# Softmax denominators of a cross attention: 128 of 512 columns of one addition move from VectorE to GpSimd

## The chip, the cores and the metric

The kernel runs on one core of a Trainium2 chip. A core has TensorE for matrix products, VectorE, ScalarE and GpSimd for elementwise work, SyncE that issues the transfers, an on-chip memory of 128 partitions, and a smaller one (PSUM) into which TensorE writes. Each engine runs its own list of instructions in order, and the lists wait for one another on semaphores. The metric is the time of one execution on the device in microseconds (us).

## The reference

One Perceiver-like block on 512 tokens of width 512, in float32: a cross attention to the 512 tokens themselves and to 8192 context tokens (8 heads of 64), an attention through a small latent, and two layers of local attention with a feed-forward network. The change touches only the cross attention:

```python
k = jnp.concatenate([k1, k2], axis=1)
v = jnp.concatenate([v1, v2], axis=1)
sim = jnp.einsum('bihd,bjhd->bhij', q1, k) * scale
attn = jax.nn.softmax(sim, axis=-1)
out = jnp.einsum('bhij,bjhd->bihd', attn, v)
```

Here `i` runs over 512 queries and `j` over 8704 keys.

## The kernel before

The kernel works in two passes over the keys. Pass one (0 to about 560 us) projects keys and values in 17 chunks of 512 keys and stores them in device memory. Pass two (about 565 to 1147 us) is the cross attention itself: for each of 8 heads it goes over the 17 chunks. Then come the output product, the latent attention and the two local layers.

A chunk in pass two is four key tiles of 128 keys, taken as two pairs: `j = 0` is tiles 0 and 1, `j = 1` is tiles 2 and 3. A pair lies in a PSUM buffer `SP[k]` of 128 x 2 x 512 (keys by tiles by queries), of which there are three, used in turn. For each pair:

- TensorE computes the scores (`cross_scores`, L598 and L599), and a chunk later the products with the values (`cross_values`, L610 and L611).
- ScalarE takes the exponential twice (`cross_probs`): L958 writes a rounded high part into `PHR[:, k]`, L959 the full value back into `SP[k]`. Ahead of `j = 0` it waits for `den_last >= g - 1`, where `g` counts chunks over all heads: GpSimd must have finished the chunk two before.
- VectorE (`cross_lo`) subtracts the high part from the full value (L1239, into `PLR[:, k]`), and then adds the full value to an accumulator `DA` for the softmax denominators: both tiles of `j = 0` (L1248, 1024 columns), and the first tile of `j = 1`, the third of the chunk (L1250, 512 columns). That addition frees the PSUM buffer (`s_free`), for which TensorE waits three pairs later.
- GpSimd cannot be given `SP[k]`, so it adds the fourth tile from its parts into its own accumulator `DP`: high part (L1520), then low part (L1523), each instruction waiting for the one ahead. L1523 also waits for VectorE's low part (`pl_done`); its end is `den_last`. In chunk 0 of a head one instruction (L1515) writes high plus low. In chunk 1 of the next head `den_total` (L1534, L1537) adds up the three accumulators of the head before.

Between the chunks VectorE has a few more instructions per head: `take_out` in chunk 1 (L1258), the inverse of the denominators in chunk 14 (L1263 and L1132), the scaling in chunk 16 (L1272). Every engine goes through heads and chunks by `over_head`: chunks 0 and 1 (0 to 2 in head 0) written out, a loop of 4 x 3 chunks, and the rest written out. The order on each engine is the order of the code; nothing is scheduled.

Of the kernel before, what the change touches and what calls it, by code (L numbers as in the profile page):

```python
# [9 lines left out]
ALU = mybir.AluOpType  # L10
AX_X = mybir.AxisListType.X

P = 128
N = 512
# [32 lines left out]
APPROX = H // 2 * QT  # L47
KV = 2
BODY = 3

V_QS, V_KS, V_LG, V_LB, V_B2, V_B1A, V_B1G = 0, 64, 128, 132, 136, 140, 140 + FT
V_N = 140 + 2 * FT
# [32 lines left out]
def build(nc, x_t, ctx_t, wq1, w1, w2, wo_a, bo, wq_b, wdown, wkup, wvup, wo_b,  # L85
          wqkv, wo_c, vecs, wffn, rope, k_dram, v_dram, out_t):
    with ExitStack() as st:
        def sem(name):
            return st.enter_context(nc.semaphore(name))

        def sb(stack, name, shape, dt=F32):
            return stack.enter_context(nc.sbuf_tensor(name, shape, dt))
# [27 lines left out]
        with ExitStack() as first:  # L120
            T1 = sb(first, "k_ring", [P, BODY, CHUNK], F32R)
            T2 = sb(first, "k_one_ring", [P, BODY, CHUNK], F32R)
            V = sb(first, "v_ring", [P, BODY, NT, 2 * DH], F32R)
            with ExitStack() as project:
# [5 lines left out]
            PHR = sb(first, "p_hi_ring", [P, 3, 2, N], F32R)  # L130
            PLR = sb(first, "p_lo_ring", [P, 3, 2, N], F32R)
# [50 lines left out]
        def banks(name):  # L182
            return st.enter_context(nc.psum_tensor(name, [P, 2, N], F32))
        SP = [banks(f"scores{t}") for t in range(3)]
# [23 lines left out]

        t_in, v_in = [sem(f"t_in{r}") for r in range(BODY)], [sem(f"v_in{r}") for r in range(BODY)]
        s_ready, e_hi, e_done, pl_done = sem("s_ready"), sem("e_hi"), sem("e_done"), sem("pl_done")  # L210
        s_free, pv_pair, den_last = sem("s_free"), sem("pv_pair"), sem("den_last")
        ol_ready, o_out, den_sum = sem("ol_ready"), sem("o_out"), sem("den_sum")
        den_half, ds_half = sem("den_half"), sem("ds_half")

        ln_mean, ln_var, ln_root = sem("ln_mean"), sem("ln_var"), sem("ln_root")
        ln_centered, ln_squared = sem("ln_centered"), sem("ln_squared")
# [39 lines left out]
        def first_chunks(h):  # L256

            return 2 if h else BODY

        def pass_of(h, c):  # L260
            return CHUNKS * h + c

        def is_chunk(c, *numbers):
            return isinstance(c, int) and c in numbers

        def over_head(eng, step):

            for h in range(H):
                for c in range(first_chunks(h)):
                    step(h, c, pass_of(h, c), pass_of(h, c) % BODY)  # L270
                g0 = pass_of(h, first_chunks(h))
# [6 lines left out]
        def pair_slot(g, j, r):  # L278

            return (2 * r + j) % BODY  # L280
# [822 lines left out]
        def _(dve):  # L1103
            tt = nc.vector.tensor_tensor
# [125 lines left out]
            def cross_lo(h, c, g, j, r):  # L1230

                pi = 2 * g + j
                k = pair_slot(g, j, r)
                dve.wait_ge(e_done, pi + 1)
                if not (isinstance(pi, int) and pi < 3):
                    dve.wait_ge(pv_pair, pi - 2)
                if j == 0 and not (isinstance(g, int) and g < 2):
                    dve.wait_ge(den_last, g - 1)
                tt(PLR[:, k, :, :], SP[k][:], PHR[:, k, :, :], ALU.subtract).then_inc(pl_done, 1)  # L1239
                acc = DA[:, h % 2]  # L1240
                if j == 0 and is_chunk(c, 0):
                    if h >= 2:
                        dve.wait_ge(den_sum, h - 1)
                    nc.vector.tensor_copy(acc, SP[k][:]).then_inc(s_free, 1)
                    return
                dve.wait_ge(s_free, pi)
                if j == 0:
                    tt(acc, acc, SP[k][:], ALU.add).then_inc(s_free, 1)  # L1248
                else:
                    tt(acc[:, 0, :], acc[:, 0, :], SP[k][:, 0, :], ALU.add).then_inc(s_free, 1)  # L1250

            def rows_of(h):
                return slice(h % 2 * DH, (h % 2 + 1) * DH)
# [227 lines left out]
        def _(pool):  # L1481
            gt = nc.gpsimd.tensor_tensor
# [23 lines left out]
            def step(h, c, g, r):  # L1506

                k = pair_slot(g, 1, r)
                acc = DP[:, h % 2, :]
                pool.wait_ge(e_hi, 2 * g + 2)  # L1510
                if is_chunk(c, 0):
                    if h >= 2:
                        pool.wait_ge(den_sum, h - 1)
                    pool.wait_ge(pl_done, 2 * g + 2)
                    gt(acc, PHR[:, k, 1, :], PLR[:, k, 1, :], ALU.add).then_inc(den_last, 1)  # L1515
                    return
                if h and is_chunk(c, 1):
                    den_total(h - 1)
                pool.wait_ge(den_last, g)
                gt(acc, acc, PHR[:, k, 1, :], ALU.add).then_inc(den_half, 1)  # L1520
                pool.wait_ge(den_half, half_count(h, g))
                pool.wait_ge(pl_done, 2 * g + 2)
                gt(acc, acc, PLR[:, k, 1, :], ALU.add).then_inc(den_last, 1)  # L1523

            def half_count(h, g):

                return g - h

            def den_total(h):
# [7 lines left out]
                gt(DS[:], DS[:], DP[:, h % 2, :], ALU.add).then_inc(den_sum, 1)  # L1537

            over_head(pool, step)
            den_total(H - 1)  # L1540

# [43 lines left out]
            with pool.Fori(0, DEPTH) as l:  # L1585
                pool.wait_ge(vec_in, l * 16 + 16)
                for part, off in enumerate((V_QS, V_KS)):
                    hd = DH // 2
                    g = VEC[:, off:off + DH].unsqueeze(1)
# [118 lines left out]
```

## Time and profile before

| what | value |
|---|---|
| median of 3 runs | 1927.92 us |
| lowest and highest run | 1924.75 and 1930.8 us |
| the profiled execution | 1922.63 us |
| its span, first to last instruction | 1920.5 us |
| busy over the span: TensorE | 1795.5 us, 93% |
| VectorE | 1318.5 us, 69% |
| ScalarE | 945.6 us, 49% |
| GpSimd | 679.0 us, 35% |
| first and last start of L1239, VectorE's first instruction of a pair | 571.0 and 1142.3 us |

In the profile PE is TensorE, PEld its weight loads, DVE VectorE, ACT ScalarE, POOL GpSimd, SP SyncE. The busy shares are averages over stages with different limits, so the stage of the change has to be read by itself. Matmuls overlap one another in the records, so a busy TensorE is not a full one. A number behind `x` is a count. In brackets stands how long the engine was idle ahead of an instruction and which instruction ended that.

### The profile page before, as it was taken

Reading aid. Unit: us, or ns where it says so; the run is one execution under the profiler, and the core shown is the slowest. Engines: PE = TensorE matmul, PEld = TensorE weight load, DVE = VectorE, ACT = ScalarE, POOL = GpSimd, SP = SyncE. Lnnn points to the kernel's source line nnn. Section 1 sums busy time; section 2 is a strip of 40 time slices with the busy share of each in tenths; the row PEclk is TensorE's granted clock in tenths of the full one; section 3 lists DMA queues with packets and bytes.
Section 4 is the critical chain, followed back from the end, with each engine's and each line's share of the span. In section 5 each row is a group of like instructions: output and inputs, shape, how many; then the busy total and the mean of one; then the engine's idle time right before and its main releaser. Section 6 shows DMA issues by size and latency. Waiting matters only on the chain.

```text
span 1920.5 us, 25557 instructions
## 1 busy us (share of the span) xinstructions
PE 1795.5 (93%) x7170; PEld 1217.6 (63%) x7170; DVE 1318.5 (69%) x1608; ACT 945.6 (49%) x1306; POOL 679.0 (35%) x566
## 2 busy tenths in 40 slices
PE   6999999999989899999999989889979899978998
PEld 3666666666647576776676765364548578457586
DVE  3777787777869799999999982293385421476212
ACT  4222222222139799999999971462245333355232
POOL 3111111111006566656666650051034334235042
PEclk8999999999989899999999998898987899979799
DMA  4676677766555655455545430100310211110021
GB/s 175 162 178 172 172 179 174 178 173 168 138 148 165 211 161 162 153 158 160 158 154 164 151 101 4 44 1 1 128 44 1 81 54 64 52 44 1 17 84 54
DMA packets 160389, 220.24 MB, mean 115 GB/s; under 512 B 14208, under 2 KB 84224, under 8 KB 159168
## 3 DMA queue, kind: packets, MB, share of 16 engines
q1 hardware_dynamic: 160320, 219.38, 39.5%
q8 instruction: 37, 0.61, 0.1%
q14 instruction: 32, 0.26, 0.0%
HBM read 144.74 MB, written 72.35 MB: 113 GB/s over the span
## 4 chain that ended last, share of the span: by engine, by line
PE 70%; issue 14%; DVE 9%; POOL 3%; ACT 2%; DMA 2%; SPq 0%; DVEq 0%; POOLq 0%; ACTq 0%
PE out L542 19%; PE out L610 7%; PE scores L598 6%; PE out L611 6%; PE scores L599 6%; PE scores L563 5%; PE scores L674 3%; PE out L852 2%; PE scores L707 1%; PE scores L836 1%; PE scores L852 1%; DVE cross_max L1215 1%; DVE p_lo_ring L1239 1%; ACT q_hi_twice L873 1%; PE out L719 1%
## 5 line engine op out<-in xcount | busy, mean ns | idle before, releaser
L1215 DVE TENSOR_REDUCE cross_max<-scores 128x1024 f32 (+1 forms) x272 | 318.9, 1220 | 103.3 <-PE scores L563 103.3
L1239 DVE TENSOR_TENSOR p_lo_ring<-scores,p_hi_ring 128x1024 fp32r<-128x1024 f32 x272 | 330.7, 1216 | 14.3 <-ACT scores L959 13.5
L958 ACT ACTIVATE p_hi_ring<-scores 128x1024 fp32r<-128x1024 f32 x272 | 279.4, 1027 | 50.0 <-PE scores L599 46.4
L959 ACT ACTIVATE scores<-scores 128x1024 f32<-128x1024 f32 x272 | 277.7, 1021 | 0.0
L598 PE MATMUL scores<-q_hi_twice,k_ring 128*128 128x512 f32 x544 | 229.8, 422 | 9.5 <-DMA k_one_ring<-k_kept 7.9
L610 PE MATMUL out<-p_hi_ring,v_ring 128*128 128x512 f32 x544 | 230.2, 423 | 6.1 <-DVE p_lo_ring L1239 6.0
L1523 POOL TENSOR_TENSOR den_last<-den_last,p_lo_ring 128x512 f32<-128x512 f32 x128 | 166.2, 1298 | 155.1 <-DVE p_lo_ring L1239 154.6
L599 PE MATMUL scores<-q_lo_shift,k_one_ring 65*128 65x512 f32 x544 | 218.1, 401 | 0.0
L1495 POOL TENSOR_TENSOR ctx_lo<-probs,ctx_hi 128x512 fp32r<-128x512 f32 x64 | 82.5, 1291 | 381.8 <-ACT ctx_hi L873 381.8
L611 PE MATMUL out<-p_lo_ring,v_ring 128*128 128x512 f32 x544 | 214.9, 395 | 0.0
L873 ACT ACTIVATE out_acc<-out 128x512 fp32r<-128x512 f32 (+2 forms) x108 | 64.6, 598 | 222.8 <-PE out L542 217.0
L1520 POOL TENSOR_TENSOR den_last<-den_last,p_hi_ring 128x512 f32<-128x512 f32 x128 | 165.4, 1292 | 21.8 <-ACT p_hi_ring L958 5.5
L1248 DVE TENSOR_TENSOR den_pairs<-den_pairs,scores 128x1024 f32<-128x1024 f32 x128 | 154.6, 1208 | 0.0
L610 PEld LDWEIGHTS out<-p_hi_ring,v_ring 128*128 128x128 f32 x544 | 102.5, 188 | 80.8 <-DVE p_lo_ring L1239 55.5
L598 PEld LDWEIGHTS scores<-q_hi_twice,k_ring 128*128 128x128 f32 x544 | 104.0, 191 | 60.4 <-DVE den_pairs L1248 28.5
L1625 POOL TENSOR_TENSOR c_v_hi_lo<-ffn_ring,c_k_hi_lo 128x1024 fp32r<-128x1024 f32 (+1 forms) x44 | 81.0, 1862 | 173.0 <-ACT c_k_hi_lo L873 172.6
L873 ACT ACTIVATE probs_hi<-out 128x512 fp32r<-128x512 f32 x68 | 40.7, 599 | 186.8 <-PE out L542 186.8
L599 PEld LDWEIGHTS scores<-q_lo_shift,k_one_ring 65*128 65x128 f32 x544 | 104.6, 192 | 19.7 <-issue 1.4
L611 PEld LDWEIGHTS out<-p_lo_ring,v_ring 128*128 128x128 f32 x544 | 103.3, 190 | 15.7
L563 PE MATMUL scores<-probs_hi,q_hi_twice 64*128 64x512 f32 x544 | 100.5, 447 | 0.0
L1250 DVE TENSOR_TENSOR den_pairs<-den_pairs,scores 128x512 f32<-128x512 f32 x136 | 91.8, 675 | 0.0
L542 PE MATMUL out<-ctx_hi,w_kv_hi 128*128 128x512 f32 x256 | 76.6, 421 | 13.8 <-DVE out_acc L1206 7.3
(262 smaller groups left out, 3203.3 us busy)
## 6 DMA issues: line engine op xcount, KB each, us to landing
v_kept<-out_acc SPq DMA_DIRECT2D x68, 512.0 KB, 3.4
k_ring<-k_kept SPq DMA_DIRECT2D x136, 256.0 KB, 3.0
v_ring<-v_kept SPq DMA_DIRECT2D x136, 256.0 KB, 2.7
k_kept<-probs_hi SPq DMA_DIRECT2D x136, 128.0 KB, 2.3
k_kept<-probs_lo SPq DMA_DIRECT2D x136, 128.0 KB, 2.2
k_one_ring<-k_kept SPq DMA_DIRECT2D x136, 128.0 KB, 3.2
ffn_ring<-wffn SPq DMA_DIRECT2D x22, 768.0 KB, 4.4
probs<-ctx_t SPq DMA_DIRECT2D x64, 256.0 KB, 4.2
```

Source lines behind the costliest of these rows:

```text
L542: last = mm(OB2[:, x % 2, :], a, b, start=(y == 0), stop=(y == len(passes) - 1))
L563: last = mm(SP[j % 3][:, a, :], QD[rows, 2 * p + a, qt * P:(qt + 1) * P], KH[rows, p, :], start=True, stop=True)
L598: mm(SP[k][:, y, :], T1[:, r, t * P:(t + 1) * P], QD[:, h, :], start=True, stop=False)
L599: last = mm(SP[k][:, y, :], T2[0:DH + 1, r, t * P:(t + 1) * P], Q2[0:DH + 1, h, :], start=False, stop=True)
L610: mm(OB2[:, h % 2, :], V[:, r, t, :], PHR[:, k, y, :], start=(c == 0 and t == 0), stop=False)
L611: last = mm(OB2[:, h % 2, :], V[:, r, t, :], PLR[:, k, y, :], start=False, stop=(c == CHUNKS - 1 and t == NT - 1))
L958: nc.scalar.activation(PHR[:, k, :, :], SP[k][:], ACT.Exp, scale=SCALE_A).then_inc(e_hi, 1)
L959: nc.scalar.activation(SP[k][:], SP[k][:], ACT.Exp, scale=SCALE_A).then_inc(e_done, 1)
L1215: nc.vector.tensor_reduce(CMX[:, 2 * p:2 * p + 2, qt, at].rearrange("p h c -> p (h c)"), SP[j % 3][:], AX_X, ALU.max).then_inc(ap_used, 1)
L1239: tt(PLR[:, k, :, :], SP[k][:], PHR[:, k, :, :], ALU.subtract).then_inc(pl_done, 1)
L1520: gt(acc, acc, PHR[:, k, 1, :], ALU.add).then_inc(den_half, 1)
L1523: gt(acc, acc, PLR[:, k, 1, :], ALU.add).then_inc(den_last, 1)
```

## The change

VectorE's addition for the third key tile of a chunk covers columns (queries) 0 to 383 in place of 0 to 511. The remaining 128 columns go into GpSimd's accumulator: since GpSimd does not read `SP[k]`, they take two instructions of 128 columns per chunk, one with the high part and one with the low part. All four instructions of a chunk write the same accumulator, and each waits for the one ahead of it: `den_half` counts two per chunk, `den_quarter` one in each chunk but a head's first, and the last of the four raises `den_last`. `den_total` still adds up the same three accumulators and comes to the same sum.

```diff
+SHARE = 3 * P
...
-        den_half, ds_half = sem("den_half"), sem("ds_half")
+        den_half, den_quarter, ds_half = sem("den_half"), sem("den_quarter"), sem("ds_half")
...
                 if j == 0:
                     tt(acc, acc, SP[k][:], ALU.add).then_inc(s_free, 1)
                 else:
-                    tt(acc[:, 0, :], acc[:, 0, :], SP[k][:, 0, :], ALU.add).then_inc(s_free, 1)
+                    tt(acc[:, 0, 0:SHARE], acc[:, 0, 0:SHARE], SP[k][:, 0, 0:SHARE], ALU.add).then_inc(s_free, 1)
...
                     pool.wait_ge(pl_done, 2 * g + 2)
-                    gt(acc, PHR[:, k, 1, :], PLR[:, k, 1, :], ALU.add).then_inc(den_last, 1)
+                    gt(acc, PHR[:, k, 1, :], PLR[:, k, 1, :], ALU.add).then_inc(den_half, 1)
+                    pool.wait_ge(den_half, half_count(g) - 1)
+                    gt(acc[:, SHARE:N], acc[:, SHARE:N], PHR[:, k, 0, SHARE:N], ALU.add).then_inc(den_half, 1)
+                    pool.wait_ge(den_half, half_count(g))
+                    gt(acc[:, SHARE:N], acc[:, SHARE:N], PLR[:, k, 0, SHARE:N], ALU.add).then_inc(den_last, 1)
                     return
                 if h and is_chunk(c, 1):
                     den_total(h - 1)
                 pool.wait_ge(den_last, g)
                 gt(acc, acc, PHR[:, k, 1, :], ALU.add).then_inc(den_half, 1)
-                pool.wait_ge(den_half, half_count(h, g))
+                pool.wait_ge(den_half, half_count(g) - 1)
+                gt(acc[:, SHARE:N], acc[:, SHARE:N], PHR[:, k, 0, SHARE:N], ALU.add).then_inc(den_half, 1)
+                pool.wait_ge(den_half, half_count(g))
                 pool.wait_ge(pl_done, 2 * g + 2)
-                gt(acc, acc, PLR[:, k, 1, :], ALU.add).then_inc(den_last, 1)
-
-            def half_count(h, g):
+                gt(acc, acc, PLR[:, k, 1, :], ALU.add).then_inc(den_quarter, 1)
+                pool.wait_ge(den_quarter, quarter_count(h, g))
+                gt(acc[:, SHARE:N], acc[:, SHARE:N], PLR[:, k, 0, SHARE:N], ALU.add).then_inc(den_last, 1)
+
+            def half_count(g):
+
+                return 2 * g + 2
+
+            def quarter_count(h, g):
 
                 return g - h
```

The lines below the insertions move down: L1239, L1248 and L1250 become L1240, L1249 and L1251, and `den_total` becomes L1547 and L1550.

GpSimd in the loop of pass two, before: one chunk and the loop's own instructions around it, with what each waits for in brackets (`den_last` is the accumulator and also the semaphore of its last addition; `e_hi` is ScalarE's high part, `pl_done` VectorE's low part).

```order
L272 ISA
L1520 TENSOR_TENSOR den_last<-den_last,p_hi_ring 128x512 [waits den_last,e_hi]
L1521 REGISTER_ALU
L1523 TENSOR_TENSOR den_last<-den_last,p_lo_ring 128x512 [waits pl_done,den_half]
L1510 ISA
```

GpSimd at the same place now:

```order
L273 ISA
L1525 TENSOR_TENSOR den_last<-den_last,p_hi_ring 128x512 [waits den_last,e_hi]
L1526 REGISTER_ALU
L1527 TENSOR_TENSOR den_last<-den_last,p_hi_ring 128x128 [waits den_half]
L1530 TENSOR_TENSOR den_last<-den_last,p_lo_ring 128x512 [waits pl_done,den_half]
L1531 REGISTER_ALU
L1532 TENSOR_TENSOR den_last<-den_last,p_lo_ring 128x128 [waits den_quarter]
L1511 ISA
```

Behind each 512-column addition stands one of 128 columns that waits for it; the wait for VectorE's low part stays on the third instruction, and `den_last` is now raised by the fourth.

GpSimd from the last chunk of a head to chunk 1 of the next, before (L1515 is chunk 0 of the new head, L1534 and L1537 are `den_total` of the old one):

```order
L1520 TENSOR_TENSOR den_last<-den_last,p_hi_ring 128x512 [waits den_last,e_hi]
L1523 TENSOR_TENSOR den_last<-den_last,p_lo_ring 128x512 [waits pl_done,den_half]
L1515 TENSOR_TENSOR den_last<-p_hi_ring,p_lo_ring 128x512 [waits pl_done,den_sum,e_hi]
L1534 TENSOR_TENSOR den_sum<-den_pairs 128x512 [waits fin_den,s_free,e_hi]
L1537 TENSOR_TENSOR den_sum<-den_sum,den_last 128x512 [waits den_last,ds_half]
L1520 TENSOR_TENSOR den_last<-den_last,p_hi_ring 128x512 [waits den_last]
L1523 TENSOR_TENSOR den_last<-den_last,p_lo_ring 128x512 [waits pl_done,den_half]
```

GpSimd from the low parts of the last chunk to chunk 1 now:

```order
L1530 TENSOR_TENSOR den_last<-den_last,p_lo_ring 128x512 [waits pl_done,den_half]
L1532 TENSOR_TENSOR den_last<-den_last,p_lo_ring 128x128 [waits den_quarter]
L1516 TENSOR_TENSOR den_last<-p_hi_ring,p_lo_ring 128x512 [waits pl_done,den_sum,e_hi]
L1518 TENSOR_TENSOR den_last<-den_last,p_hi_ring 128x128 [waits den_half]
L1520 TENSOR_TENSOR den_last<-den_last,p_lo_ring 128x128 [waits den_half]
L1547 TENSOR_TENSOR den_sum<-den_pairs 128x512 [waits fin_den,s_free,e_hi]
L1550 TENSOR_TENSOR den_sum<-den_sum,den_last 128x512 [waits den_last,ds_half]
L1525 TENSOR_TENSOR den_last<-den_last,p_hi_ring 128x512 [waits den_last]
L1527 TENSOR_TENSOR den_last<-den_last,p_hi_ring 128x128 [waits den_half]
L1530 TENSOR_TENSOR den_last<-den_last,p_lo_ring 128x512 [waits pl_done,den_half]
L1532 TENSOR_TENSOR den_last<-den_last,p_lo_ring 128x128 [waits den_quarter]
```

Chunk 0 has three instructions where it had one, all ahead of `den_total`, and chunk 1 behind it has four where it had two.

## Rows read from the trace of the kernel before

**Rows 1.** Busy time by stretch, pass two: us, then each engine, clock, DMA, GB/s

```profile
575.00:1143.00 568.00, 554.65 (x2223) 394.75 (x2221) 557.39 (x567) 519.42 (x545) 357.87 (x277) 0.99 0.52 160
```

**Rows 2.** Timeline, VectorE, one chunk: start, duration, instruction, idle before

```profile
901.88 1.22 DVE L1239 TENSOR_TENSOR p_lo_ring<-scores,p_hi_ring 128x1024 fp32r<-128x1024 f32 x1
903.02 1.21 DVE L1248 TENSOR_TENSOR den_pairs<-den_pairs,scores 128x1024 f32<-128x1024 f32 x1
904.15 1.22 DVE L1239 TENSOR_TENSOR p_lo_ring<-scores,p_hi_ring 128x1024 fp32r<-128x1024 f32 x1
905.28 0.68 DVE L1250 TENSOR_TENSOR den_pairs<-den_pairs,scores 128x512 f32<-128x512 f32 x1
905.89 1.22 DVE L1239 TENSOR_TENSOR p_lo_ring<-scores,p_hi_ring 128x1024 fp32r<-128x1024 f32 x1
```

**Rows 3.** Timeline, GpSimd, the same chunk

```profile
905.51 1.30 POOL L1523 TENSOR_TENSOR den_last<-den_last,p_lo_ring 128x512 f32<-128x512 f32 x1 [1.25 <-DVE p_lo_ring L1239]
906.95 1.29 POOL L1520 TENSOR_TENSOR den_last<-den_last,p_hi_ring 128x512 f32<-128x512 f32 x1
```

**Rows 4.** Timeline, ScalarE, where nothing holds it

```profile
719.46 1.03 ACT L958 ACTIVATE p_hi_ring<-scores 128x1024 fp32r<-128x1024 f32 x1
720.39 1.02 ACT L959 ACTIVATE scores<-scores 128x1024 f32<-128x1024 f32 x1
...
723.23 1.03 ACT L958 ACTIVATE p_hi_ring<-scores 128x1024 fp32r<-128x1024 f32 x1
```

**Rows 5.** Timeline, GpSimd and ScalarE, start of head 2

```profile
723.23 1.30 POOL L1515 TENSOR_TENSOR den_last<-p_hi_ring,p_lo_ring 128x512 f32<-128x512 f32 x1 [3.31 <-DVE p_lo_ring L1239]
...
724.48 1.31 POOL L1534 TENSOR_TENSOR den_sum<-den_pairs 128x512 f32<-128x512 f32 x1
...
727.14 1.29 POOL L1520 TENSOR_TENSOR den_last<-den_last,p_hi_ring 128x512 f32<-128x512 f32 x1
...
728.51 1.28 POOL L1523 TENSOR_TENSOR den_last<-den_last,p_lo_ring 128x512 f32<-128x512 f32 x1
...
729.88 1.03 ACT L958 ACTIVATE p_hi_ring<-scores 128x1024 fp32r<-128x1024 f32 x1 [0.26 <-POOL den_last L1523]
```

**Rows 6.** Costliest groups of the page: busy, mean ns, idle before and its end

```profile
L1523 POOL TENSOR_TENSOR den_last<-den_last,p_lo_ring 128x512 f32<-128x512 f32 x128 | 166.2, 1298 | 155.1 <-DVE p_lo_ring L1239 154.6
...
L1250 DVE TENSOR_TENSOR den_pairs<-den_pairs,scores 128x512 f32<-128x512 f32 x136 | 91.8, 675 | 0.0
```

**Rows 7.** Timeline, GpSimd, 128 columns without a wait between

```profile
1363.36 0.46 POOL L1592 TENSOR_TENSOR rope_scaled<-rope_tables,layer_vectors 128x128 f32<-128x128 f32 x1
1363.77 0.46 POOL L1594 TENSOR_TENSOR rope_scaled<-rope_tables,layer_vectors 128x128 f32<-128x128 f32 x1
```

**Rows 8.** Groups by form, GpSimd, local attention, 128 columns in place

```profile
L1559 POOL TENSOR_TENSOR den_ring<-den_ring,probs 128x128 f32<-128x128 f32 x32 | 17.7, 570 | 0.0
```

**Rows 9.** Timeline, VectorE, chunks 14 and 16 of head 1

```profile
709.62 0.17 DVE L1263 RECIPROCAL den_inverse<-out 128x4 f32<-128x4 f32 x1
...
711.01 1.22 DVE L1239 TENSOR_TENSOR p_lo_ring<-scores,p_hi_ring 128x1024 fp32r<-128x1024 f32 x1
...
719.00 0.67 DVE L1272 TENSOR_TENSOR out_heads<-out_heads,out 64x512 f32<-64x512 f32 x1
719.60 1.21 DVE L1239 TENSOR_TENSOR p_lo_ring<-scores,p_hi_ring 128x1024 fp32r<-128x1024 f32 x1
```

**Rows 10.** Line L1515: duration min/median/max, first and last start

```profile
L1515 POOL TENSOR_TENSOR den_last<-p_hi_ring,p_lo_ring x8: 1262/1294/1305, 574.7 to 1077.8; 128x512 f32<-128x512 f32 x8
```

**Rows 11.** Timeline, TensorE, behind its stand in head 1

```profile
647.69 0.76 PE L598 MATMUL scores<-q_hi_twice,k_ring 128*128 128x512 f32 x1 [7.87 <-DMA k_one_ring<-k_kept]
648.25 0.63 PE L599 MATMUL scores<-q_lo_shift,k_one_ring 65*128 65x512 f32 x1
648.68 0.63 PE L598 MATMUL scores<-q_hi_twice,k_ring 128*128 128x512 f32 x1
```

**Rows 12.** Busy time by stretch, the same place

```profile
645.00:650.00 5.00, 2.31 (x6) 1.86 (x7) 0.00 (x0) 0.23 (x1) 0.00 (x0) 0.50 1.05 289
```

## The prediction

> **What bounds the kernel now.** I read the share of busy time by stretch first, then the costliest groups, the waits, and then the instructions in order of time for one chunk and for one head's start. In pass two (575 to 1143 us, 8 heads of 17 chunks) VectorE is busy 557.4 of 568 us and GpSimd 357.9, with TensorE's granted clock at 0.99 [rows 1]. So VectorE has no room and GpSimd seems to have a third of the stretch free. In order of time VectorE runs back to back: the four instructions of a chunk start at 901.88, 903.02, 904.15 and 905.28, the next chunk's first at 905.89, a chunk of 4.0 us [rows 2]. GpSimd in that chunk issues L1523 and L1520, and waits 1.25 us for VectorE's residual (L1239) before L1523 [rows 3], 154.6 us over its 128 runs [rows 6]. ScalarE, where nothing holds it, takes 3.77 us for a chunk (719.46 to 723.23) [rows 4]. So VectorE sets the pace at 4.0, with ScalarE 0.23 below it.
>
> One place goes another way. At the start of a head GpSimd also runs the two additions of `den_total` (L1534, L1537), and there it is last: ScalarE's L958 at 729.88 waited 0.26 us for L1523 of chunk 1 [rows 5]. The cause is the wait `den_last >= g - 1` ahead of each chunk's first exponential: GpSimd may finish one chunk behind, no more.
>
> **What the change removes.** L1250 runs 136 times, 675 ns each [rows 6], and falls from 512 to 384 columns. By starts, 1024 columns (L1248) take 904.15 - 903.02 = 1.13 us and 512 (L1250) 905.89 - 905.28 = 0.61 [rows 2], so 128 columns are (1.13 - 0.61) / 4 = 0.13 us. VectorE's chunk would be 4.00 - 0.13 = 3.87, and 136 x 0.13 = 18 us is the most that can come off; ScalarE's 3.77 lies below that.
>
> **What it adds: two 128-column instructions per chunk on GpSimd, each waiting for the one ahead.** I take starts, not durations. Two 512-column instructions that do not depend on each other start 1.25 us apart (723.23, 724.48); where the second waits for the first it is 1.37 (727.14 to 728.51, L1523 with its two waits) [rows 5], and in the loop 1.44 (905.51 to 906.95, L1520) [rows 3]. So a hand-over adds about 0.12 or 0.19. Independent 128-column instructions start 0.41 apart (1363.36, 1363.77) [rows 7]. Before has no hand-over between two such small instructions. For the new single waits I take the larger figure, that of the loop [rows 3]; L1530 has the two waits of the old L1523, so the smaller [rows 5]. One chunk on GpSimd is then 1.44 (L1525 to L1527) + 0.41 + 0.12 (to L1530) + 1.44 (to L1532) + 0.41 + 0.19 (to the next L1525) = 4.0 us.
>
> GpSimd's durations would have said otherwise: 2 x 1.298 + 2 x 0.46 = 3.52 us [rows 6, 7]. The Trainium skill (Perfetto Trace Analysis, GPSIMD Engine Instruction) says to time GpSimd by the spacing of starts and not by the reported duration; the trace agrees, with 1.44 of spacing against 1.30 of duration [rows 3]. By durations GpSimd would keep 0.35 us of room beside VectorE's 3.87; by spacing it has none.
>
> **So in the loop** GpSimd takes VectorE's place at 4.0: VectorE's 0.13 becomes waiting, and nothing is gained.
>
> **At the head's start** there is a price. Chunk 0 on GpSimd was 1.25 us to the next start; it becomes 1.44 + 0.60 + 0.41 = 2.45. `den_total` stays at 727.14 - 724.48 = 2.66. Chunk 1, from L1520's start to L1523's end, was 1.37 + 1.28 = 2.65 [rows 5]; it becomes 1.44 + 0.53 + 1.44 + 0.46 = 3.87. Together 2.4 us more ahead of the `den_last` that ScalarE already waits for there. Behind that L958 stand VectorE's L1239, TensorE's L610 and the next scores; all shift.
>
> **What comes back within the head.** VectorE's extras at chunks 14 and 16 (1.39 us, 709.62 to 711.01, and 0.60, 719.00 to 719.60) [rows 9] lie fully on the path now. Paced by GpSimd, the chain from a `den_last` to the residual that GpSimd needs two chunks later is 0.1 to L958, 2.0 to the end of L959 and VectorE's start (719.46 to 720.39, and 1.02) [rows 4], 2.26 (L1239, L1248), 1.22 (L1239 again) and 0.14 to GpSimd's start (904.15 + 1.22 to 905.51) [rows 2, 3], 5.7 us, and GpSimd gets there after 0.14 + 4.0 + 1.44 + 0.53 = 6.1. So 0.35 us of an extra is hidden, at each of the two. At the next chunk 0, whose first instruction reads the residual, GpSimd is there after 3.95 and waits 1.8.
>
> **Sum.** A head is then 2.45 + 2.66 + 16 x 4.0 + (1.39 - 0.35) + (0.60 - 0.35) + 1.8 = 72.2 us. Before, L1515 starts at 723.23 in head 2 and at 1077.8 in head 7 [rows 5, 10]: 354.6 / 5 = 70.9. So 1.3 us more in each of heads 2 to 6, 6.5. Head 1 has chunk 0 hidden in a transfer wait (TensorE stands 7.87 us for k_one_ring at 647.69) [rows 11], so 1.2 less: 0.1. Head 7 has no next chunk 0 to catch up in: its start 2.4, less 0.7 hidden, plus 0.6 for the last quarter ahead of the closing `den_total`: 2.3. Head 0 has no `den_total`: 0. The sum is +9; the ends below lie further above than below, so I take +10. The profiled execution took 1922.63 (span 1920.5), 5.3 under the median of 1927.92; so 1932.6 against the profile and **1938 us** against the median.
>
> **Bounds of the new instructions.** If every hand-over costs 0.12, GpSimd's chunk is 1.37 + 0.53 + 1.37 + 0.53 = 3.80 and VectorE's 3.87 sets the pace. If every one costs 0.19 it is 4.08, 1.3 us a head more: near +20. The in-place 128-column rows of the local attention take 570 ns [rows 8] against 460 [rows 7]; at 0.11 more each the chunk is 4.22, 3.7 us a head more: near +36. But L1523, in place too, keeps a mean of 1298 ns over pass two, no more than independent instructions have [rows 5, 6], so I stay with 0.41. Below nothing: were the 128 columns free on GpSimd, 18 us would go.
>
> **Rivals.**
> 1. GpSimd has the room that its 63% share shows, and VectorE's 18 us come off: 1910. For it: the shares of rows 1. Against it: the spacing, and the 0.26 us wait at the head's start that is there already. The Trainium skill (Perfetto Trace Analysis, Identifying the Most-Contended Engine) tells to find the busiest engine by occupancy and optimize it first; the shares agree that this is VectorE. 6%.
> 2. Not slower: the hand-overs are all short. It decides where GpSimd's chunk falls under VectorE's 3.87. A head's start still costs 0.53 x 2 + 0.1 + 1.1 = 2.2, and 14 chunks give back 0.13 each, 1.8: +0.4 a head, +3 in all, 1931. For it: the 1.37 in a head's start. Against: every L1523 to L1520 spacing of the loop. 19%.
> 3. The 128-column instructions are slowed, or the head's new stall of 2.4 us lets TensorE's clock fall. After its 7.87 us stand TensorE started its matmuls 0.43 us apart [rows 11], at a granted clock of 0.50 [rows 12], its 1.2 GHz level; at 2.4 GHz, where pass two has 0.99 [rows 1], they take half. Over ten matmuls that is 10 x 0.21 = 2 us more, over six heads 12, beside the +10: 1950; the slowed instructions reach 1964. For it: those rows. Against: there TensorE had stood for 7.87 us, not for 2.4. 13%.
>
> **How the numbers follow.** The forecast (GpSimd paces, +4 to +16: 1932 to 1944) has 62%. A measurement of this kernel can tell 0.3%, 5.8 us: slower begins at 1933.7, faster under 1922.1. Of the forecast 55 are slower and 7 the same; rival 2 is the same with 18 and faster with 1; rival 1 is faster with 6; rival 3 is slower. So slower 0.68, same 0.25, faster 0.07. The range 1924 to 1953 leaves out rival 1 and the upper part of rival 3.
>
> **What would show it.** In the profile of the changed kernel the wait of GpSimd's L1530 for VectorE's residual should shrink from 154.6 us in total [rows 6] to under 30, and ScalarE's L958 should wait for L1532 in most chunks. GpSimd's four starts should lie 1.44, 0.53, 1.44 and 0.60 apart; VectorE should show gaps ahead of L1240 (the old L1239), and one of over 2 us in chunk 3 of each head from 2 on. The stages outside pass two should keep their lengths. I am wrong if L1530 still waits for VectorE in the loop (rival 1 or 2), or if the chunk is 4.2 (rival 3).

## The result, and the profile after

The changed kernel takes 1937.26 us (median of 7 runs, 1933.19 to 1942.21); the kernel before, on the same chip, 1923.84 us (7 runs). The ratio is 1.0081 with an interval of 1.0049 to 1.0112: slower by 13.4 us. The forecast of 1938 us lies on it, though the loss is larger than the +10 of the sum, since the runs of before were 4 us faster here than the median that I started from.

The profiled execution has a span of 1931.0 us, 10.5 more than before. Busy time of pass two, columns as in [rows 1]:

```profile
575.00:1156.00 581.00, 558.17 (x2224) 399.06 (x2223) 546.80 (x567) 519.04 (x546) 484.06 (x548) 0.99 0.50 157
```

VectorE lost 10.6 us of work and GpSimd gained 126, while the stretch became 13 us longer: VectorE now stands about 34 us in it where it stood 11. Its first and last residual (571.4 and 1155.1 us, where before had 571.0 and 1142.3) give pass two 583.7 us in place of 571.3, so +12.4; the rest of the kernel took 2 us less. That rest is not the change: from the last residual to the end the runs of this study lie between 774.8 and 781.9 us, with no order. The length of pass two is the cleaner measure, and I use it below beside the ratios; it is not free of chance either, since it holds the transfer wait at the start of head 1, whose chunk 0 takes between 12.0 and 15.6 us in the runs of this study.

The groups of the page after that answer to [rows 6], and those beside them:

```profile
L1240 DVE TENSOR_TENSOR p_lo_ring<-scores,p_hi_ring 128x1024 fp32r<-128x1024 f32 x272 | 331.7, 1220 | 37.9 <-ACT scores L960 33.4
L959 ACT ACTIVATE p_hi_ring<-scores 128x1024 fp32r<-128x1024 f32 x272 | 278.9, 1025 | 63.4 <-PE scores L600 42.3
L1530 POOL TENSOR_TENSOR den_last<-den_last,p_lo_ring 128x512 f32<-128x512 f32 x128 | 165.6, 1294 | 28.2 <-DVE p_lo_ring L1240 21.4
L611 PEld LDWEIGHTS out<-p_hi_ring,v_ring 128*128 128x128 f32 x544 | 103.3, 190 | 90.9 <-DVE p_lo_ring L1240 62.4
```

GpSimd's wait for the residual fell from 154.6 to 21.4 us. But the other three rows form a ring: VectorE waits for ScalarE, ScalarE for TensorE, TensorE for VectorE. No engine of the three waits for GpSimd in the main: ScalarE's 15.8 us behind L1532 are eight waits, one at the start of each head.

GpSimd in the loop, in order of time (start, duration):

```profile
894.41 1.30 POOL L1525 TENSOR_TENSOR den_last<-den_last,p_hi_ring 128x512 f32<-128x512 f32 x1
895.79 0.46 POOL L1527 TENSOR_TENSOR den_last<-den_last,p_hi_ring 128x128 f32<-128x128 f32 x1
896.33 1.30 POOL L1530 TENSOR_TENSOR den_last<-den_last,p_lo_ring 128x512 f32<-128x512 f32 x1
897.71 0.46 POOL L1532 TENSOR_TENSOR den_last<-den_last,p_lo_ring 128x128 f32<-128x128 f32 x1
898.31 1.29 POOL L1525 TENSOR_TENSOR den_last<-den_last,p_hi_ring 128x512 f32<-128x512 f32 x1
```

The spacings are 1.38, 0.54, 1.38 and 0.60, together 3.90. In the next chunk L1530 waits 0.26 for VectorE. GpSimd therefore has a little room, VectorE (3.87) has a little, and yet the loop's chunks last 3.87 to 3.91 and 4.07 to 4.13 by turns, 4.00 on average. What holds it is to be read across engines. Two chunks, one path picked from the timeline of all engines:

```profile
894.93 1.22 DVE L1240 TENSOR_TENSOR p_lo_ring<-scores,p_hi_ring 128x1024 fp32r<-128x1024 f32 x1
...
896.20 0.19 PEld L611 LDWEIGHTS out<-p_hi_ring,v_ring 128*128 128x128 f32 x1 [0.28 <-DVE p_lo_ring L1240]
...
897.23 0.39 PE L599 MATMUL scores<-q_hi_twice,k_ring 128*128 128x512 f32 x1
...
898.51 1.03 ACT L959 ACTIVATE p_hi_ring<-scores 128x1024 fp32r<-128x1024 f32 x1
...
900.67 1.23 DVE L1240 TENSOR_TENSOR p_lo_ring<-scores,p_hi_ring 128x1024 fp32r<-128x1024 f32 x1
...
901.81 1.21 DVE L1249 TENSOR_TENSOR den_pairs<-den_pairs,scores 128x1024 f32<-128x1024 f32 x1
...
902.94 1.22 DVE L1240 TENSOR_TENSOR p_lo_ring<-scores,p_hi_ring 128x1024 fp32r<-128x1024 f32 x1
```

A residual of `j = 1` releases TensorE's products with the values; behind those, in TensorE's list, stand the scores of the next `j = 0`; behind them ScalarE's two exponentials, the residual of that pair, its sum (L1249) and the next residual of `j = 1`: 902.94 - 894.93 = 8.01 us for two chunks. The sum of `j = 1`, which the change shortened, is not on this path.

The start of a head after (head 3; GpSimd, ScalarE, VectorE, then TensorE), answering to [rows 5]:

```profile
796.25 1.29 POOL L1516 TENSOR_TENSOR den_last<-p_hi_ring,p_lo_ring 128x512 f32<-128x512 f32 x1 [2.87 <-DVE p_lo_ring L1240]
...
798.59 1.29 POOL L1547 TENSOR_TENSOR den_sum<-den_pairs 128x512 f32<-128x512 f32 x1
...
801.21 1.28 POOL L1525 TENSOR_TENSOR den_last<-den_last,p_hi_ring 128x512 f32<-128x512 f32 x1
...
804.47 0.46 POOL L1532 TENSOR_TENSOR den_last<-den_last,p_lo_ring 128x128 f32<-128x128 f32 x1
...
805.02 1.03 ACT L959 ACTIVATE p_hi_ring<-scores 128x1024 fp32r<-128x1024 f32 x1 [2.37 <-POOL den_last L1532]
...
807.15 1.23 DVE L1240 TENSOR_TENSOR p_lo_ring<-scores,p_hi_ring 128x1024 fp32r<-128x1024 f32 x1 [2.20 <-ACT scores L960]
...
808.52 0.49 PE L611 MATMUL out<-p_hi_ring,v_ring 128*128 128x512 f32 x1 [1.85 <-DVE p_lo_ring L1240]
...
810.06 0.63 PE L600 MATMUL scores<-q_lo_shift,k_one_ring 65*128 65x512 f32 x1
...
810.49 0.63 PE L599 MATMUL scores<-q_hi_twice,k_ring 128*128 128x512 f32 x1
...
811.66 1.02 ACT L959 ACTIVATE p_hi_ring<-scores 128x1024 fp32r<-128x1024 f32 x1 [0.85 <-PE scores L600]
```

The wait for `den_last` was 0.23 to 0.26 us in heads 2 to 7 and is 2.37 to 2.41, and it runs through to VectorE and TensorE. One microsecond after TensorE resumed, its matmuls start 0.43 apart, where 0.23 is usual. The stretch there:

```profile
810.00:812.00 2.00, 2.00 (x6) 1.54 (x5) 2.00 (x3) 1.15 (x2) 1.84 (x3) 0.50 0.00 0
```

The granted clock is 0.50, its 1.2 GHz level, until 813.05, and ScalarE waits for scores again. The same happened in head 5 (slow starts from 956.76 to 959.32), but not in heads 2, 4, 6 and 7; the 0.99 of the whole pass does not show it.

### The profile page after: what moved, and what is told of

The parts are those of the page before. It is cut to its first block, busy times and chain, and to the rows that moved or that the text cites. A ratio compares the mean times of both kernels' runs of the same rounds, so it can differ in the third digit from the quotient of the medians.

```text
span 1931.0 us, 25925 instructions
## 1 busy us (share of the span) xinstructions
PE 1797.9 (93%) x7170; PEld 1220.5 (63%) x7170; DVE 1305.5 (68%) x1608; ACT 944.8 (49%) x1306; POOL 805.9 (42%) x838
## 4 chain that ended last, share of the span: by engine, by line
PE 53%; issue 22%; DVE 13%; POOL 6%; ACT 3%; DMA 1%; DVEq 1%; SPq 0%; POOLq 0%; ACTq 0%
PE out L543 19%; PE scores L564 5%; PE scores L675 3%; DVE den_pairs L1249 3%; PE out L611 2%; DVE p_lo_ring L1240 2%; PE scores L599 2%; PE scores L600 2%; PE out L612 2%; PE out L853 2%; DVE den_pairs L1251 2%; PE scores L708 1%; PE scores L837 1%; PE scores L853 1%; DVE cross_max L1216 1%
## 5 line engine op out<-in xcount | busy, mean ns | idle before, releaser
L1240 DVE TENSOR_TENSOR p_lo_ring<-scores,p_hi_ring 128x1024 fp32r<-128x1024 f32 x272 | 331.7, 1220 | 37.9 <-ACT scores L960 33.4
L959 ACT ACTIVATE p_hi_ring<-scores 128x1024 fp32r<-128x1024 f32 x272 | 278.9, 1025 | 63.4 <-PE scores L600 42.3
L611 PE MATMUL out<-p_hi_ring,v_ring 128*128 128x512 f32 x544 | 232.6, 428 | 15.8 <-DVE p_lo_ring L1240 15.7
L1530 POOL TENSOR_TENSOR den_last<-den_last,p_lo_ring 128x512 f32<-128x512 f32 x128 | 165.6, 1294 | 28.2 <-DVE p_lo_ring L1240 21.4
L1249 DVE TENSOR_TENSOR den_pairs<-den_pairs,scores 128x1024 f32<-128x1024 f32 x128 | 154.9, 1210 | 0.0
L793 PE MATMUL scores<-w_qkv_then_out,y_res 128*128 128x512 f32 x192 | 83.3, 593 | 3.7 <-DVE y_res L1474 2.9
```

Of the source, the lines that this page charges most:

```text
L611: mm(OB2[:, h % 2, :], V[:, r, t, :], PHR[:, k, y, :], start=(c == 0 and t == 0), stop=False)
L959: nc.scalar.activation(PHR[:, k, :, :], SP[k][:], ACT.Exp, scale=SCALE_A).then_inc(e_hi, 1)
L1530: gt(acc, acc, PLR[:, k, 1, :], ALU.add).then_inc(den_quarter, 1)
```

## The experiments

Two theories of the loop. A: occupancy paces it (VectorE before, GpSimd or VectorE after). B: the ring of waits above, 8.0 us for two chunks, paces it, the same 4.0 as VectorE's full occupancy before only by coincidence; then the change can give nothing in the loop, and its cost lies at the heads' starts. The table has pass two from the first to the last residual, and the mean spacing of `j = 0` residuals from chunk 4 to chunk 12: eight spacings, since where long and short chunks alternate an odd number would tilt the mean (heads 2 to 5, worked out from the timelines). The 4.16 and 4.17 of single heads are one long chunk each, behind a stretch at the low clock; pool_only has such a stretch in head 7 too and edge_only in head 6.

| kernel | ratio to before (95%) | pass two, us | loop chunk, us |
|---|---|---|---|
| before | | 571.3 | 4.00 |
| after | 1.0081 (1.0049 to 1.0112) | 583.7 | 4.00; 4.16 in heads 3 and 5 |
| out384 | 0.9974 (0.9954 to 0.9994) | 565.3 | 3.99 |
| in384 | 0.9848 (0.9798 to 0.9898) | 545.0 | 3.83 |
| vec_only | 0.9974 (0.9951 to 0.9998) | 566.2 | 3.99 |
| pool_only | 1.0085 (1.0064 to 1.0107) | 589.3 | 4.00; 4.17 in heads 3 and 5 |
| edge_only | 1.0085 (1.0067 to 1.0103) | 587.4 | 4.00; 4.17 in heads 2 and 4 |
| noedge | 0.9997 (0.9985 to 1.0010) | 568.8 | 3.99 |
| swap0 | 1.0001 (0.9989 to 1.0013) | 571.0 | 4.02 |
| swap_share | 0.9976 (0.9965 to 0.9987) | 568.4 | 4.01 |
| in_share | 0.9941 (0.9923 to 0.9960) | 559.8 | 3.95 |
| out384_hi | 0.9922 (0.9901 to 0.9944) | 557.6 | 3.90 |
| noedge_hi | 0.9949 (0.9933 to 0.9966) | 562.2 | 3.90 |
| hi_only | 0.9986 (0.9969 to 1.0003) | 571.7 | 3.99 |

**The same cut outside and inside the ring: out384 and in384.** On the kernel before, 384 columns are taken off one of VectorE's two sums and left out of the denominators.

```diff
out384:
-  tt(acc[:, 0, :], acc[:, 0, :], SP[k][:, 0, :], ALU.add).then_inc(s_free, 1)
+  tt(acc[:, 0, 0:P], acc[:, 0, 0:P], SP[k][:, 0, 0:P], ALU.add).then_inc(s_free, 1)
in384:
-  tt(acc, acc, SP[k][:], ALU.add).then_inc(s_free, 1)
+  flat = lambda t: t.rearrange("p a n -> p (a n)")[:, 0:5 * P]
+  tt(flat(acc), flat(acc), flat(SP[k][:]), ALU.add).then_inc(s_free, 1)
```

> The kernel before with VectorE's addition for the third key tile (L1250) cut from 512 to 128 columns and nothing put in its place; GpSimd as before. (The 384 columns are left out of the denominators, and one is added to them once a head so that they are not zero.) VectorE loses 0.40 us a chunk, at a place that is not in the chain residual of j = 1, values, next scores, exponentials, residual of j = 0, addition of j = 0, residual of j = 1. Theory A (VectorE's occupancy sets the loop's 4.0 us, as the prediction had it): the chunk falls to ScalarE's 3.77, about -0.22 x 130 = -28 us. Theory B (that chain takes 8.0 us for two chunks, before and after the change): the chunk stays at 3.98 to 4.0, and only VectorE's extras in chunks 1, 14 and 16 get a little cover; 0 to -6 us.

> The kernel before with the same 384 columns cut at the other place: the addition for the first two key tiles (L1248) from 1024 to 640 columns, L1250 left at 512; GpSimd as before. (These columns too are left out of the denominators, with one added once a head.) VectorE loses the same 0.40 us a chunk, but now inside the chain of theory B. Theory A: the same as the cut outside, about -28 us. Theory B: the chain falls from 8.0 to 7.6 us for two chunks, the chunk to 3.80 to 3.85, about -0.17 x 130 = -22 us, where the cut outside gives 0 to -6.

VectorE in the loop of out384, where the third row has to wait:

```profile
895.60 1.22 DVE L1239 TENSOR_TENSOR p_lo_ring<-scores,p_hi_ring 128x1024 fp32r<-128x1024 f32 x1
896.74 0.28 DVE L1250 TENSOR_TENSOR den_pairs<-den_pairs,scores 128x128 f32<-128x128 f32 x1
897.37 1.23 DVE L1239 TENSOR_TENSOR p_lo_ring<-scores,p_hi_ring 128x1024 fp32r<-128x1024 f32 x1 [0.36 <-ACT scores L959]
```

And in in384, two chunks from one residual of `j = 0` to the next but one:

```profile
889.50 1.23 DVE L1239 TENSOR_TENSOR p_lo_ring<-scores,p_hi_ring 128x1024 fp32r<-128x1024 f32 x1
890.64 0.81 DVE L1249 TENSOR_TENSOR den_pairs<-den_pairs,scores 128x640 f32<-128x640 f32 x1
...
897.15 1.22 DVE L1239 TENSOR_TENSOR p_lo_ring<-scores,p_hi_ring 128x1024 fp32r<-128x1024 f32 x1
```

VectorE is relieved of 0.4 us a chunk in both. Off the path (out384) the loop stays at 3.99 and the relief turns into waiting for ScalarE; on the path (in384) two chunks take 7.65 us here and the chunk falls to 3.83 on average. A falls. The total alone would not have told: in384's -26 us of pass two are near the -28 that A had forecast, and some 9 of them lie outside the loop, in chunks 1 and 14 to 16. The shorter sum of `j = 0` also frees its buffer earlier, so this pair of runs does not yet tell B from a ring over that buffer. The Trainium skill (Perfetto Trace Analysis, Identifying the Most-Contended Engine) says to optimize the engine of highest occupancy first; VectorE had it, 98% of the pass. These two runs agree with the rule in one instruction, where 0.4 us were worth 0.17 a chunk in the loop, and differ from it in the other, where they were worth nothing.

**The two halves of the change: vec_only and pool_only.** vec_only is VectorE's cut with GpSimd as before; pool_only is GpSimd as after with VectorE's 512 columns kept.

```diff
vec_only (on before):
-  tt(acc[:, 0, :], acc[:, 0, :], SP[k][:, 0, :], ALU.add).then_inc(s_free, 1)
+  tt(acc[:, 0, 0:3 * P], acc[:, 0, 0:3 * P], SP[k][:, 0, 0:3 * P], ALU.add).then_inc(s_free, 1)
pool_only (on after):
-  tt(acc[:, 0, 0:SHARE], acc[:, 0, 0:SHARE], SP[k][:, 0, 0:SHARE], ALU.add).then_inc(s_free, 1)
+  tt(acc[:, 0, :], acc[:, 0, :], SP[k][:, 0, :], ALU.add).then_inc(s_free, 1)
```

> The change's VectorE side alone: L1250 at 384 columns, GpSimd as before, so that the last 128 columns of the third key tile are left out of the denominators (one is added to them once a head). Theory A: VectorE's chunk is 3.87 and GpSimd has room, -0.13 x 130 = -17 us. Theory B: nothing in the loop, which stays at 3.98 to 4.0; 0 to -4 us.

> The change's GpSimd side alone: its four additions a chunk, with VectorE's L1250 left at 512 columns, so that 128 columns of the third key tile are counted twice. Theory A (GpSimd paces the loop): as the changed kernel, +9 to +15 us, the loop at 3.9 to 4.0. Theory B: the loop stays at VectorE's 4.0, each head's start costs 2 to 2.5 us in heads 2 to 7 and half of it in head 1, as in the changed kernel, +12 to +18 us: the columns taken from VectorE bring nothing that could be seen missing here.

Of the 18 us that VectorE's cut could give, 5 came, and the loop kept its 3.99: the 5 lie around the chunks with extra instructions. GpSimd's half alone costs the whole loss and more (+18.0 of pass two, with three stretches at the low clock where the change has two), with the loop at 4.00. The halves add up, +18.0 and -5.1 against +12.4.

**By place: edge_only and noedge.** The change in chunks 0 and 1 of a head alone, and from chunk 2 on alone.

```diff
edge_only (on after):
-  tt(acc[:, 0, 0:SHARE], acc[:, 0, 0:SHARE], SP[k][:, 0, 0:SHARE], ALU.add).then_inc(s_free, 1)
+  n = SHARE if is_chunk(c, 0, 1) else N
noedge (on before):
-  tt(acc[:, 0, :], acc[:, 0, :], SP[k][:, 0, :], ALU.add).then_inc(s_free, 1)
+  n = N if is_chunk(c, 0, 1) else SHARE
both:
+  tt(acc[:, 0, 0:n], acc[:, 0, 0:n], SP[k][:, 0, 0:n], ALU.add).then_inc(s_free, 1)
...  (GpSimd's additions at the same chunks)
```

> The change in chunks 0 and 1 of each head alone; from chunk 2 on VectorE adds all 512 columns and GpSimd has two additions a chunk, as before. Theory B (the cost lies at the heads' starts, the loop is held by the chain): 2.4 us in heads 2 to 7 and 1.2 in head 1, +12 to +16 us, as much as the whole change. Rival C (GpSimd's load over the whole head matters, as in the prediction's sum, and a start alone is caught up later): the loop has GpSimd room again, so the start's 2.4 us stay but nothing is added later, and VectorE's extras stay on the path: +9 to +16; what tells them apart is the kernel with the starts spared.

> The change from chunk 2 of each head on; in chunks 0 and 1 VectorE adds all 512 columns and GpSimd has its one and two additions, as before. Theory B: the loop stays at 3.98 to 4.0 us a chunk and the heads' starts are those of before, so -4 to +3 us against before. Theory A in its two forms: if VectorE's occupancy were the bound, 3.88 us a chunk by VectorE and GpSimd both, -10 to -14; if GpSimd paced the loop at 4.0, as predicted, with no room to catch up `den_total`, +3 to +8.

edge_only has the whole loss (+16 us of pass two), noedge none (-2.5). The chunk with the stall takes 6.0 to 6.2 us in edge_only and 3.9 in noedge. So the loss is made at the heads' starts, and the alternating chunks of the loop contribute nothing either way; the 2.5 of noedge lie in the chunks next to those with extra instructions, and its ratio does not tell them from nothing.

**Pairs exchanged: swap0 and swap_share.** VectorE sums 512 columns of `j = 0` and all 1024 of `j = 1`, GpSimd takes a tile of `j = 0`; swap_share has the change on top, from chunk 2 on.

```diff
-  if j == 0 and not (isinstance(g, int) and g < 2):
-      dve.wait_ge(den_last, g - 1)
+  if j == 1 and not (isinstance(g, int) and g < 1):
+      dve.wait_ge(den_last, g)
...
-  if j == 0:
+  elif j == 1:
       tt(acc, acc, SP[k][:], ALU.add).then_inc(s_free, 1)
```

> The kernel before with the two pairs' parts exchanged: VectorE adds one tile of j = 0 (512 columns) and both of j = 1 (1024), GpSimd the other tile of j = 0; the wait on den_last moves to j = 1. VectorE's and GpSimd's work per chunk is the same, but the chain of theory B loses 0.52 us in two chunks (8.0 to 7.5). VectorE's own 4.0 us stay. Theory B: 0 to -5 us, the loop still at 3.97 to 4.0, now by VectorE alone, and ScalarE no longer waiting for the scores in each chunk. Theory A: 0.

> The exchange of pairs together with the change from chunk 2 of each head on: VectorE adds 384 columns of the first tile and both tiles of j = 1, GpSimd the second tile and the last 128 columns of the first, all of j = 0. VectorE 3.87 us a chunk, GpSimd 3.88, the chain 7.5 for two. Theory B: the chunk falls to 3.87 to 3.92, -0.1 x 120 = -12 us against before (-8 to -16), where the change with spared starts but without the exchange gives about 0. Theory A: the same as without the exchange.

Both expectations on the loop missed: it stays at 4.02 and 4.01, and swap_share gained 0.24%, under 5 us, where I had 12. I had thought that moving the long sum to the other pair would break the path. There are two paths, though, one through each pair, mirror images; the one that carries the 1024-column sum is the long one, whichever pair that is. In swap_share it runs from the residual of `j = 0` at 892.42 over the values (893.69), the scores of `j = 1` (894.72), ScalarE (895.99), that pair's residual (898.12) and its sum (899.26) to the residual of `j = 0` at 900.39: 7.97 us for two chunks. The 0.24% of swap_share lie at chunk 14 (5.1 us for 5.39) and in chunks 2, 15 and 16, 0.13 each.

**The share inside the ring: in_share.** From chunk 2 on the 128 columns come off the sum of `j = 0`, and GpSimd adds them ahead of its own tile.

```diff
 if j == 0:
-  tt(acc, acc, SP[k][:], ALU.add).then_inc(s_free, 1)
+  n = 2 * N if is_chunk(c, 1) else N + SHARE
+  a, b = (t.rearrange("p y n -> p (y n)")[:, 0:n] for t in (acc, SP[k][:]))
+  tt(a, a, b, ALU.add).then_inc(s_free, 1)
```

> The change's share moved to the other pair, from chunk 2 of every head on: VectorE's sum of pair j=0 takes 896 of 1024 columns (all of tile 0, the first 384 of tile 1), its sum of pair j=1 is the full 512 again, and GpSimd adds the last 128 columns of tile 1 (high, then low) ahead of its own tile. Chunks 0 and 1 are as in the kernel before. The sum of j=0 lies inside the two-chunk chain, the sum of j=1 outside it. Theory B (the two-chunk chain paces the loop): in the one-chunk experiment with 640 columns the loop fell by some 0.17 to 0.2 us a chunk; here the sum falls by about 0.13 us, the chain from 8.0 to 7.87 for two chunks, 3.93 a chunk, so about 0.06 x 15 chunks x 8 heads = 7 us under the kernel before: ratio near 0.996 (0.994 to 0.9985). Theory A (occupancy of VectorE and GpSimd paces the loop): GpSimd's 3.88 and VectorE's 3.87 are those of the run with the change from chunk 2 on, so the same as that run: ratio near 0.9997 (0.9985 to 1.001).

This version beats both kernels: 1912.25 us against 1925.8, a ratio of 0.9941. But the loop is only part of it. GpSimd there:

```profile
747.76 1.29 POOL L1553 TENSOR_TENSOR den_last<-den_last,p_lo_ring 128x512 f32<-128x512 f32 x1
749.28 0.46 POOL L1544 TENSOR_TENSOR den_last<-den_last,p_hi_ring 128x128 f32<-128x128 f32 x1 [0.23 <-POOL den_last L1553]
749.82 0.46 POOL L1547 TENSOR_TENSOR den_last<-den_last,p_lo_ring 128x128 f32<-128x128 f32 x1
750.44 1.29 POOL L1550 TENSOR_TENSOR den_last<-den_last,p_hi_ring 128x512 f32<-128x512 f32 x1 [0.16 <-POOL den_last L1547]
751.81 1.29 POOL L1553 TENSOR_TENSOR den_last<-den_last,p_lo_ring 128x512 f32<-128x512 f32 x1
```

All that GpSimd waits for in these lines is itself: its chunk is now 3.96 to 4.05, and the loop went to 3.95, not to the 3.93 of theory B. Of some 1.6 us saved in a head, 0.5 are in the loop, 0.6 in chunk 14 (4.8 us in place of 5.39) and the rest in chunks 2, 15 and 16. So this run speaks for B over A by its ratio, but does not measure B's size.

**The link cut: out384_hi, noedge_hi, hi_only.** TensorE's products with the values are released by ScalarE's high part in place of VectorE's residual.

```diff
-  pe.wait_ge(pl_done, 2 * g + j + 1)
+  pe.wait_ge(e_hi, 2 * g + j + 1)
...
-  last = mm(OB2[:, h % 2, :], V[:, r, t, :], PLR[:, k, y, :], start=False, stop=(c == CHUNKS - 1 and t == NT - 1))
+  last = mm(OB2[:, h % 2, :], V[:, r, t, :], PHR[:, k, y, :], start=False, stop=(c == CHUNKS - 1 and t == NT - 1))
```

> The kernel before with two things left out: the sum of pair j=1 on VectorE is 128 columns wide (as in the run that cut it), and TensorE's products with the values take the high part of the exponentials twice, so that they wait for ScalarE's first exponential and no longer for VectorE's residual; the number and size of the matmuls stay. The link from VectorE's residual to TensorE is cut. Theory B (the loop of waits residual, values, next scores, exponentials, residual holds the loop at 4.0): the loop falls from 3.99 to the next limit, ScalarE's 3.77 or TensorE's own 16 matmuls at 0.235, 3.76: about 3.8, 0.2 x 14 chunks x 8 heads = 21 us under the run with the cut sum alone (1921), so 1890 to 1905, ratio 0.984 to 0.991. Rival D (the link that holds the loop is the other one, from VectorE's sum of j=0 over the freed buffer to the next scores): the loop stays at 3.99 and the ratio at 0.997.

> The change from chunk 2 of every head on, with the values fed from the high part twice (the low part's products are left out in favour of the high part's; the number of matmuls stays), so that TensorE does not wait for VectorE's residual. VectorE's chunk is 3.87 and GpSimd's 3.88. Theory B: with the link cut the loop falls from 3.99 to 3.88, 0.11 x 14 x 8 = 12 us under the run without the cut (1923): ratio 0.992 to 0.996, and GpSimd's fourth instruction is followed at once by the first. Rival D: it stays at 3.99, ratio 0.998 to 1.001.

> The kernel before with the values fed from the high part twice (low part's products left out, number of matmuls unchanged), VectorE untouched. VectorE needs its 4.0 us a chunk whatever TensorE does. Theory B and rival D: the loop stays at 4.0, with VectorE without a gap; ratio 0.997 to 1.001. If TensorE's own list, and not VectorE, held the loop, it would fall with the removed wait: ratio under 0.99.

noedge and noedge_hi have the same instructions on VectorE and GpSimd. VectorE's waits in noedge, then GpSimd in noedge_hi:

```profile
L1240 DVE TENSOR_TENSOR p_lo_ring<-scores,p_hi_ring 128x1024 fp32r<-128x1024 f32 x272 | 331.3, 1218 | 21.5 <-ACT scores L960 17.8
```

```profile
895.27 1.29 POOL L1528 TENSOR_TENSOR den_last<-den_last,p_hi_ring 128x512 f32<-128x512 f32 x1
896.64 0.46 POOL L1530 TENSOR_TENSOR den_last<-den_last,p_hi_ring 128x128 f32<-128x128 f32 x1
897.17 1.29 POOL L1533 TENSOR_TENSOR den_last<-den_last,p_lo_ring 128x512 f32<-128x512 f32 x1
898.54 0.46 POOL L1535 TENSOR_TENSOR den_last<-den_last,p_lo_ring 128x128 f32<-128x128 f32 x1
899.14 1.29 POOL L1528 TENSOR_TENSOR den_last<-den_last,p_hi_ring 128x512 f32<-128x512 f32 x1
```

With the link the chunks alternate between 3.9 and 4.07; without it they are 3.86 to 3.94 throughout, mean 3.90, with GpSimd back to back at 3.87 in the lines above. This is what B said, and it tells B from rival D. The time fell by 9 us by the ratios and 6.6 in pass two, where I had 12: the 0.09 comes in 11 chunks of a head, not in 14, and chunk 0 of head 1 with its transfer wait took 2.7 longer. With VectorE untouched (hi_only) cutting the link gives nothing in the loop: before, occupancy and ring both stood at 4.0, and each alone sufficed. out384_hi fell to 3.90, short of B's 3.8, and its ratio missed the 0.984 to 0.991: there TensorE's wait for VectorE's sum to free the buffer grew from 23.6 to 43.0 us, so rival D's link looks next in line, which no run shows by cutting it. In noedge_hi the same wait grew from 22.0 to 48.6. So what holds noedge_hi at 3.90 stays open: occupancy is close at 3.87, but out384_hi, where VectorE needs some 3.6 (4.0 less 0.4), stands at 3.90 too.

## Why the prediction was right or wrong, point by point

- **VectorE sets the pace of the loop: wrong as a reason.** It was full, but the ring of waits held the same 4.0. I looked for the engine without a gap and stopped. The sign was in the trace: ahead of VectorE's residual at 901.88 [rows 2] ScalarE's L959 started at 900.65 and took 1.02, so its data were ready at 901.67, 0.21 us earlier. About the same lies between such an end and a residual that waits for it after (806.96 and 807.15 in head 3's start): VectorE was full and just served in time.
- **"GpSimd takes VectorE's place at 4.0": the step that failed.** The loop gained nothing, as forecast, but GpSimd needs 3.90 and does not set the pace; that the sum had 4.0 for a chunk and the loop has it was luck, since the mis-sized GpSimd chunk is as long as the ring that I had not seen. The mis-sized term is the hand-over: I took the 0.19 of [rows 3] for the new single waits; the spacings of 1.38 and 0.54 give 0.12 to 0.13, and only the last step of the chunk, 0.60, has 0.19. Rival 2 was right in its condition (short hand-overs), and wrong that VectorE's 3.87 would then show. ScalarE's L959 did not wait for L1532 "in most chunks" but 8 times in all. L1530's wait for VectorE did shrink under 30 us, to 21.4, but it is still there, in 49 of 128 chunks, which I had named as a sign of being wrong.
- **The head's start: right.** Predicted 2.45, 2.66 and 3.87, measured 2.34, 2.62 and 3.72, so 2.1 more ahead of `den_last` where I had 2.4. The gap of over 2 us in front of VectorE is there (2.04 to 2.24 in heads 2 to 7).
- **What comes back: wrong in its parts.** Chunk 14 took 5.41 us after and 5.39 before; no 0.35 was hidden. What came back was 0.13 in chunks 0 and 15 of a head, and in heads 2, 4 and 6 in chunks 1 and 16 as well. At the next chunk 0 GpSimd waits 2.9 for VectorE's residual where I had 1.8.
- **The sum.** By starts of L1516 (723.90, 796.25, 869.90, 942.52, 1016.18 and 1088.85; of L1515 before 723.23, 794.22, 864.73, 935.73, 1006.23 and 1077.80) heads 2, 4 and 6 cost 1.1 to 1.6 us more, as the 1.3 said, and heads 3 and 5, those with the low clock, 3.15. Head 1 cost 0.8 for 0.1, head 7 1.75 for 2.3, head 0 gained 0.5: 12.4 in all for 9. So the forecast lies on the measured time with terms that were off both ways and a chunk that was right for a wrong reason.
- **Rival 3, the clock: underrated.** I gave six heads 2 us each, and 13% to it as a whole. It is no rival but a term: it came in two of six heads, beside the cost that I had, with some 1.35 us each in the chunk where TensorE is late (5.50 against 4.15). The stands of TensorE ahead of the two falls were 1.85 and 1.78 us; 1.79 in head 7 brought none. In edge_only three falls came behind stands of 1.63, 1.62 and 1.68 us, and stands of 1.86 and 1.78 brought none. So the length of a stand does not decide it; what does stays open.

Theory B is shown by in384 beside out384, which rule out occupancy alone, and by noedge_hi beside noedge, which cuts B's link and no other. What holds the loop at 3.90 once it is cut is not shown. That the loss comes from the chunks 0 and 1 is shown by edge_only and noedge. The split of the loss between the stall and the clock is read from the traces, not from a run of its own.

## What to carry to other kernels

An engine at full occupancy may share the bound with a ring of waits through several engines' lists; before moving work off it, follow the waits from an instruction until they come back to it (here two chunks on), and see whether the very instruction lies on that ring. Work moved to an engine with room in the loop still lengthens that engine's serial stretch at the loop's start, where everything behind it waits; leave those iterations as they were, and the loss is gone (noedge), then take the work from the instruction on the ring, and there is a gain (in_share, of whose 1.6 us a head the loop has 0.5).

## What I had not expected of the hardware

In this kernel VectorE and GpSimd hold each other up where VectorE reads both operands from the on-chip memory of 128 partitions and none from PSUM. The inverse of the denominators at chunk 14 of head 2, before, after and in in_share (GpSimd's instructions beside it):

```profile
779.98 1.29 POOL L1523 TENSOR_TENSOR den_last<-den_last,p_lo_ring 128x512 f32<-128x512 f32 x1 [1.26 <-DVE p_lo_ring L1239]
780.56 1.27 DVE L1132 TENSOR_TENSOR recip<-ident,den_inverse 128x512 f32<-128x512 f32 x1
```

```profile
782.29 1.29 POOL L1530 TENSOR_TENSOR den_last<-den_last,p_lo_ring 128x512 f32<-128x512 f32 x1
782.71 1.42 DVE L1133 TENSOR_TENSOR recip<-ident,den_inverse 128x512 f32<-128x512 f32 x1
783.66 0.79 POOL L1532 TENSOR_TENSOR den_last<-den_last,p_lo_ring 128x128 f32<-128x128 f32 x1
```

```profile
774.19 1.30 POOL L1550 TENSOR_TENSOR den_last<-den_last,p_hi_ring 128x512 f32<-128x512 f32 x1
775.21 0.83 DVE L1142 TENSOR_TENSOR recip<-ident,den_inverse 128x512 f32<-128x512 f32 x1
775.57 1.63 POOL L1553 TENSOR_TENSOR den_last<-den_last,p_lo_ring 128x512 f32<-128x512 f32 x1
```

In all three, and to 0.01 us in heads 1 to 7 of every run, VectorE ends 0.55 us after GpSimd's running instruction has ended (781.27 and 781.83; 783.58 and 784.13; 775.49 and 776.04), and in the second and third GpSimd's next, issued meanwhile, is stretched in turn (0.79 for 0.46, 1.63 for 1.29). Without GpSimd beside it the same shape takes 0.69. VectorE's residuals, which read one operand from PSUM, stay at 1.22 us in every run. The Trainium skill (SBUF — State Buffer, SBUF: two separate sides) tells of a pair of ports that whichever of the two starts first holds for its whole instruction, for a VectorE instruction with two operands in SBUF too; these rows agree. So where this one instruction falls against GpSimd's list is worth something: after, it starts earlier and takes 0.15 longer, which uses up the 0.13 that VectorE saves in chunk 14 (5.41 us for 5.39; in head 4 it takes 1.73, and chunk 14 is 5.72); in out384 it takes 1.66, and the 0.4 saved ahead of it is lost again (5.39); in in_share it takes 0.73 to 0.89, some 0.45 a head of that run's gain.
